# First layer norm with the tokens on the partitions, by transposes there and back

### Which function is being tuned?

```python
def _layernorm(x, axis=-1, eps=1e-05):
    m = jnp.mean(x, axis=axis, keepdims=True)
    v = jnp.var(x, axis=axis, keepdims=True)
    return (x - m) / jnp.sqrt(v + eps)

h = tokens of images * positions                # patch embedding, class token
h = jnp.concatenate([h, text_tree(x_txt)], axis=1)
h = h + attention(_layernorm(h, axis=-1))       # 16 heads of 32, causal
h = h + mixture_of_experts(_layernorm(h, axis=-1))
return h
```

### What does the change do?

The class `Norm` no longer does the first norm. A new set of functions takes four tiles (512 tokens) at a time, 18 groups in all, the last of three tiles. TensorE transposes four tiles of `hT` into one of two PSUM banks (`turn`). VectorE takes bn_stats and bn_aggr of each tile (`stats`), ScalarE the root, VectorE the reciprocal and minus mean times reciprocal (`scales`), and ScalarE writes scale * x + shift, tile by tile, from PSUM to SBUF. TensorE transposes the four tiles back into one of two other banks (`back`) and ScalarE copies them to `xT` (`put`). GpSimd has no part in it. The second norm is as before, with its counts starting from zero.

```diff
--- before.py
+++ after.py
@@ -709,8 +709,83 @@
                         x = xT[:, self.cols(k)]
                         nc.vector.tensor_tensor(x, x, bank[(3, 7)[k % 2]][:, 0:len(self.tiles(k)) * 128], ALU.mult).then_inc(self.done, 1)
 
-        norm1 = Norm(0)
-        norm2 = Norm(1)
+        NT = 4
+        NGROUPS = -(-TILES // NT)
+        x_tok = [work[:, b * NT * 128:(b + 1) * NT * 128] for b in range(2)]
+        at_n = 2 * NT * 128
+        stats_n = work[:, at_n:at_n + 2 * NT * 6].rearrange("p (b t c) -> p b t c", b=2, c=6)
+        meanvar_n = work[:, at_n + 48:at_n + 48 + 2 * NT * 2].rearrange("p (b t c) -> p b t c", b=2, c=2)
+        sd_n, rstd_n, shift_n = (work[:, at_n + 64 + k * 2 * NT:at_n + 64 + (k + 1) * 2 * NT].rearrange("p (b t) -> p b t", b=2)
+                                 for k in range(3))
+        n1_turned, n1_stats, n1_var, n1_sd, n1_rs, n1_scaled, n1_normed, n1_back, n1_done = (sem(n) for n in (
+            "n1_turned", "n1_stats", "n1_var", "n1_sd", "n1_rs", "n1_scaled", "n1_normed", "n1_back", "n1_done"))
+
+        def n1_tiles(g):
+            return range(min(NT, TILES - g * NT))
+
+        def norm1_pe(pe):
+            def turn(g):
+                if g >= 2:
+                    pe.wait_ge(n1_normed, (g - 1) * NT)
+                for j in n1_tiles(g):
+                    t = g * NT + j
+                    last = nc.tensor.transpose(bank[g % 2][:, j * 128:(j + 1) * 128], hT[:, t * 128:(t + 1) * 128], ident[:, :])
+                last.then_inc(n1_turned, 1)
+
+            def back(g):
+                pe.wait_ge(n1_normed, g * NT + len(n1_tiles(g)))
+                if g >= 2:
+                    pe.wait_ge(n1_done, g - 1)
+                for j in n1_tiles(g):
+                    last = nc.tensor.transpose(bank[2 + g % 2][:, j * 128:(j + 1) * 128], x_tok[g % 2][:, j * 128:(j + 1) * 128], ident[:, :])
+                last.then_inc(n1_back, 1)
+            turn(0)
+            turn(1)
+            for g in range(NGROUPS):
+                back(g)
+                if g + 2 < NGROUPS:
+                    turn(g + 2)
+
+        def norm1_dve(dve):
+            def stats(g):
+                n = len(n1_tiles(g))
+                dve.wait_ge(n1_turned, g + 1)
+                for j in n1_tiles(g):
+                    nc.vector.bn_stats(stats_n[:, g % 2, j, :], bank[g % 2][:, j * 128:(j + 1) * 128]).then_inc(n1_stats, 1)
+                dve.wait_ge(n1_stats, g * NT + n)
+                for j in n1_tiles(g):
+                    nc.vector.bn_aggr(meanvar_n[:, g % 2, j, :], stats_n[:, g % 2, j, :]).then_inc(n1_var, 1)
+
+            def scales(g):
+                n = len(n1_tiles(g))
+                dve.wait_ge(n1_sd, g + 1)
+                nc.vector.reciprocal(rstd_n[:, g % 2, 0:n], sd_n[:, g % 2, 0:n]).then_inc(n1_rs, 1)
+                dve.wait_ge(n1_rs, g + 1)
+                nc.vector.scalar_tensor_tensor(shift_n[:, g % 2, 0:n], meanvar_n[:, g % 2, 0:n, 0], -1.0, rstd_n[:, g % 2, 0:n],
+                                               ALU.mult, ALU.mult).then_inc(n1_scaled, 1)
+            stats(0)
+            for g in range(NGROUPS):
+                if g + 1 < NGROUPS:
+                    stats(g + 1)
+                scales(g)
+
+        def norm1_act(act):
+            def put(g):
+                n = len(n1_tiles(g))
+                act.wait_ge(n1_back, g + 1)
+                nc.scalar.copy(xT[:, g * NT * 128:(g * NT + n) * 128], bank[2 + g % 2][:, 0:n * 128]).then_inc(n1_done, 1)
+            for g in range(NGROUPS):
+                n = len(n1_tiles(g))
+                act.wait_ge(n1_var, g * NT + n)
+                nc.scalar.activation(sd_n[:, g % 2, 0:n], meanvar_n[:, g % 2, 0:n, 1], ACT.Sqrt, bias=eps_col[:, :]).then_inc(n1_sd, 1)
+                if g:
+                    put(g - 1)
+                act.wait_ge(n1_scaled, g + 1)
+                for j in n1_tiles(g):
+                    nc.scalar.activation(x_tok[g % 2][:, j * 128:(j + 1) * 128], bank[g % 2][:, j * 128:(j + 1) * 128], ACT.Identity,
+                                         scale=rstd_n[:, g % 2, j:j + 1], bias=shift_n[:, g % 2, j:j + 1]).then_inc(n1_normed, 1)
+            put(NGROUPS - 1)
+        norm2 = Norm(0)
         assert LGROUPS * PER == UNITS
 
 
@@ -952,7 +1027,7 @@
                     p = probs[v][r][:, j * MAIN:(j + 1) * MAIN]
                     nc.gpsimd.tensor_scalar(p, p, rinv[:, n:n + 1], 0.0, ALU.mult, ALU.add).then_inc(norm_done, 1)
             nc.gpsimd.memset(xT[:, TOKENS:], 0.0).then_inc(pad_ready, 1)
-            pool.wait_ge(norm1.done, norm1.over)
+            pool.wait_ge(n1_done, NGROUPS)
             stage(0, slice(0, SEQ))
             stage(1, slice(SEQ, 2 * SEQ))
             nc.gpsimd.memset(xs[:, :, SEQ:], 0.0).then_inc(pad_ready, 1)
@@ -1694,7 +1769,6 @@
             attn_masks_pool(pool)
             patch_pool(pool)
             fill_pool(pool)
-            norm1.pool(pool)
             attn_pool(pool)
             gate_pool(pool)
             norm2.pool(pool)
@@ -1705,7 +1779,7 @@
         @block.scalar
         def _(act):
             tree_act(act)
-            norm1.act(act)
+            norm1_act(act)
             attn_act(act)
             norm2.act(act)
             gate_act(act)
@@ -1721,7 +1795,7 @@
             tree_dve(dve)
             fold_dve(dve)
             dve.wait_ge(cls_done, 1)
-            norm1.dve(dve)
+            norm1_dve(dve)
             attn_dve(dve)
             norm2.dve(dve)
             gate_dve(dve)
@@ -1740,7 +1814,7 @@
             pe.wait_ge(cls_done, 1)
             fold_pe(pe)
             pe.wait_ge(fold_ev, FOLD_EV)
-            norm1.pe(pe)
+            norm1_pe(pe)
             attn_pe(pe)
             pe.wait_ge(resid, IMAGES + 1)
             norm2_gate_pe(pe)
```

### What did one profiled run look like?

The page is one execution under the profiler, slowest core; times in us unless marked ns, Lnnn a source line. Parts: engine busy times, 40 slices in busy tenths (PEclk is TensorE's granted clock), DMA queues, the critical chain, the costliest instruction groups (busy, mean ns, idle before and its releaser), DMA issues.

```text
span 2353.7 us, 68375 instructions
## 1 busy us (share of the span) xinstructions
PE 2009.6 (85%) x19382; PEld 1725.6 (73%) x19383; DVE 1367.3 (58%) x5737; ACT 1321.7 (56%) x4691; POOL 1472.3 (63%) x2265
## 2 busy tenths in 40 slices
PE   3888989999999999999990687777699999999985
PEld 3777767777677677767780566666699999999985
DVE  6777347777776777777229322222466666666655
ACT  1555348877877787778400444544355555555541
POOL 6777447677677677776500577777665655656554
PEclk7999999999999999999755789999899999999999
DMA  7899770000000000000100111111122222222249
GB/s 162 174 178 177 233 278 1 0 0 0 0 0 0 0 0 0 0 0 0 45 1 0 35 52 51 52 52 51 53 68 67 69 67 68 68 67 69 68 127 314
DMA packets 151387, 155.90 MB, mean 66 GB/s; under 512 B 27552, under 2 KB 127708, under 8 KB 149020
## 3 DMA queue, kind: packets, MB, share of 16 engines
q1 hardware_dynamic: 132278, 116.57, 19.5%
q0 software_dynamic: 19072, 38.87, 5.2%
HBM read 91.62 MB, written 63.74 MB: 66 GB/s over the span
## 4 chain that ended last, share of the span: by engine, by line
DVE 26%; PE 24%; issue 21%; POOL 13%; DMA 6%; DVEq 6%; ACT 3%; SPq 1%; POOLq 0%; ACTq 0%
POOL slot_rows L1440 9%; DVE work L1076 5%; PE bank L1494 5%; PE bank L1513 4%; DVEq L1533 4%; ACT work L1004 3%; DVE region L1090 3%; DVE region L1076 3%; PE bank L575 3%; PE bank L799 2%; DVE xT L1541 2%; PE bank L876 2%; DMA xT<-routed_rows 2%; DVE xT L1538 2%; POOL work L531 2%
## 5 line engine op out<-in xcount | busy, mean ns | idle before, releaser
L1571 POOL DMA_INDIRECT routed_rows<-xT x300 | 347.6, 1159 | 246.5 <-DVE xT L1558 155.3
L1523 ACT ACTIVATE xT<-bank,xT 128x128 f32<-128x128 f32 x1200 | 343.2, 369 | 260.9 <-PE bank L1494 260.9
L1440 POOL DMA_INDIRECT slot_rows<-work x288 | 280.1, 973 | 203.6 <-DVE work L1425 124.1
L1534 DVE COPY xT<-region 128x1028 f32 x302 | 213.8, 708 | 215.6 <-issue 200.7
L1494 PE MATMUL bank<-xT 128*128 128x128 f32 x2408 | 333.4, 282 | 0.0
L1513 PE MATMUL bank<-xT 128*128 128x128 f32 x2400 | 317.6, 275 | 0.0
L1494 PEld LDWEIGHTS bank<-xT 128*128 128x128 f32 x2408 | 293.4, 192 | 9.8 <-DVE xT L1541 0.2
L1513 PEld LDWEIGHTS bank<-xT 128*128 128x128 f32 x2400 | 292.8, 192 | 0.0
L953 POOL TENSOR_SCALAR work<-work 128x128 f32<-128x128 f32 x528 | 186.6, 383 | 113.2 <-DVE work L1082 113.2
L953 POOL TENSOR_SCALAR region<-region,work 128x128 f32<-128x128 f32 x512 | 180.9, 383 | 119.5 <-DVE work L1082 119.5
L1015 ACT ACTIVATE work<-work 128x128 f32<-128x128 f32 x528 | 204.4, 389 | 15.5 <-DVE work L1076 14.0
(11 more groups left out here) (253 smaller groups left out, 4397.2 us busy)
## 6 DMA issues: line engine op xcount, KB each, us to landing
region<-in_x_dram SPq DMA_DIRECT2D x192, 196.0 KB
slot_rows<-region SPq DMA_DIRECT2D x16, 1235.0 KB, 21.0
xT<-slot_rows SPq DMA_DIRECT2D x302, 65.0 KB, 1.8
xT<-routed_rows SPq DMA_DIRECT2D x17, 1024.0 KB, 7.7
region<-in_L_ffn_re_w_dram SPq DMA_DIRECT2D x32, 256.0 KB, 5.4
routed_rows<-xT POOLq DMA_INDIRECT x300, 2.7
slot_rows<-work POOLq DMA_INDIRECT x288, 2.3
out_dram<-xT SPq DMA_DIRECT2D x17, 256.0 KB, 5.2
```

The source lines that it names most:

```text
L1440: nc.gpsimd.indirect_dma_start(slot_rows, bass.IndirectOffsetOnAxis(ap=send_to[a][:, k:k + 1], axis=0), send[a][:, k, :], None).then_inc(s ...
L1523: nc.scalar.activation(act_r[u % 2][:, k, :], bank[2 + u % 2][:, k * 128:(k + 1) * 128], ACT.Gelu, bias=tile_w[u % 3][:, 2 * HIDDEN + k:2 ...
L1534: nc.vector.tensor_copy(tile_w[c % 3].unsqueeze(1), expert_w[:, bass.ds(e, 1), :]).then_inc(w_ready, 1)
L1571: nc.gpsimd.indirect_dma_start(routed_rows, bass.IndirectOffsetOnAxis(ap=y_to[u], axis=0), y_row[u], None).then_inc(y_sent[u], 16)
```

### How fast was the old version?

| | before |
|---|---|
| median of 3 runs | 2352.85 us (2349.88 to 2364.41) |
| the profiled execution | 2355.47 us, span 2353.7 us |
| TensorE matmul busy | 2009.6 us (85%) |
| VectorE busy | 1367.3 us (58%) |
| ScalarE busy | 1321.7 us (56%) |
| GpSimd busy | 1472.3 us (63%) |
| mean granted clock of TensorE | 0.938 of full speed |

### What was expected?

The prediction took a serial loop of waits over three engines to bound the first norm: 17 rounds of about 5.1 us, 87 us, plus 3 us filling and draining, 90 us, 34 us more than before, giving 2387 us, range 2367 to 2406 us.

### What happened to the run time?

The kernel now needs 1.3% more time.

| | before | after |
|---|---|---|
| median, first comparison | 2368.56 us (6 runs) | 2392.60 us (6 runs) |
| ratio of the two kernels, 95% interval | | 1.013 (1.0093 to 1.0167) |
| median, second comparison | 2365.49 us (13 runs) | 2393.11 us (10 runs) |
| ratio of the two kernels, 95% interval | | 1.012 (1.0085 to 1.0154) |
| the profiled execution's span | 2353.7 us | 2400.5 us |

The kernel became slower by 1.2 to 1.3%, about 28 us. The ratios are estimated together with their intervals and are not the quotients of the medians, which differ by 24.0 us in the first comparison and by 27.6 us in the second. In the later comparisons, of 13 and of 19 runs, the median of before is 2365 us, not the 2352.85 us of its first three.

A forecast was written before the change was run, and what follows sets the result against it.

The forecast's parts named there:

- The first norm stands alone on the path and its difference goes into the end: First norm: attention cannot begin before its end; its 56.4 us are removed, and the replacement's difference goes straight into the end.
- The loop, one round of 5.1 us, 90 us in all: New first norm: each group costs one full round, engine after engine; 17 rounds are 87 us, filling and draining 3 us.
- The stated lower bound of 4.1 us a round: New first norm: lower bound given for one group's round, estimated at about 5.1 us, with upper bound 6.0 us.
- TensorE's eight transposes, 1.5 us: TensorE's part of a round: eight transposes at 0.144 to 0.224 us each, 1.2 to 1.8 us, taken as 1.5.
- VectorE, statistics, aggregation, reciprocal and shift, about 1.9 us: VectorE's part of a round: four bn_stats about 1.0 to 1.1 us, four bn_aggr about 0.5, reciprocal and shift 0.33.
- ScalarE, four tiles, 1.3 us: ScalarE's normalising in a round: four tiles, each between the copy's 0.25 us and the activation's 0.39 us, 1.3 us.
- Five hand-overs, 0.4 us: Between engines in a round: some five hand-overs by semaphore, by estimate 0.4 us together.
- The root and the copy of the group before fit into the wait: ScalarE in a round: its root and its copy of the group before fit into the wait for the scales.
- The strongest other side, a round of 3.1 us by overlap: New first norm: overlapping instructions give 3.1 us rounds, 18 take 56 us, time stays 2353 us; chance within 1%: 0.17.
- The time, 2387 us: Whole kernel: 2387 us, 1.4% slower, range 2367 to 2406 us; chance 0.79 of slower by over 1%.

### Why was the prediction right, and where its terms were off?

The main cause of the slowdown is a loop of waits that the new first norm closes over three engines. TensorE may transpose group g+1 (`turn`) only when ScalarE has normalised g-1 and so freed its bank, VectorE takes the statistics of g+1 ahead of the scales of g, and ScalarE needs those scales to normalise g. Each group of four tiles thus costs 5.16 us in series, 18 groups 91.9 us, where the old norm took 56.4 us. With VectorE's two steps swapped and nothing else, a round took 3.20 us, the norm 59.8 us, and the kernel 2358.7 us, 0.9969 (0.9943 to 0.9995) of the time of before. With four banks in place of two and VectorE's order kept, the norm took 60.6 us. The Trainium skill (PSUM — Partial Sum Buffer, "Engine vs sequencer instructions") calls the queues of ScalarE and VectorE strictly first in, first out. By that rule the scales cannot pass the statistics in front of them, and the trace agrees, with ScalarE waiting 30.5 us in 17 waits for the scales.

Point by point:

- *The first norm stands alone on the path and its difference goes into the end.* In the main it did: plus 34.4 to 35.6 us in the traces' norm, plus 24 to 28 us in the medians (20 to 36 us by the interval of the second comparison's ratio). The rest is the open difference below.
- *The loop, one round of 5.1 us, 90 us in all.* Measured 5.16 us and 91.9 us. The stated lower bound of 4.1 us a round is lower than the smallest terms named for it, which add up to 4.4 us, and four bn_stats at 0.29 us are 1.16 us, not 1.1.
- *TensorE's eight transposes, 1.5 us.* Mis-sized: 1.97 us. The term had been put between the old norm's and the attention's transposes, and the granted clock of this stretch was 0.50, 1.2 GHz, where the old norm had 0.88. With TensorE's waits filled by matmuls that nobody reads, the clock was 1.00, the eight took 1.09 us, and the norm 77.0 us. The Trainium skill (TensorE: Matmul & The Clock Gate, "What's actually happening") describes a gate that grants half the clock after idleness and all of it after activity; these two traces agree. With VectorE's steps swapped TensorE waited only 1.23 us a round and had 0.52 all the same, so more than idleness may count: the matmuls that were added are not transposes, and which of the two raised the clock is not shown.
- *VectorE, statistics, aggregation, reciprocal and shift, about 1.9 us.* Measured 1.56 us; bn_stats came at 0.22 us each and bn_aggr at 0.10 us, less than the rows of other operations that had stood in for them.
- *ScalarE, four tiles, 1.3 us.* Mis-sized too: 1.50 us, with 0.38 us of busy time a tile, close to the upper bound of 0.39 us that was named. The Trainium skill (ScalarE: Activation LUTs, "What ACT_TABLE_LOAD costs") has 186 ns plus 0.833 ns a column, about 93 ns more for each operand that is a column of scalars, and an overlap of about 93 ns; by these figures a tile of 128 columns with scale and bias is an estimated 0.39 us from start to start, and the trace agrees with 0.38 us.
- *Five hand-overs, 0.4 us.* Only three stand in the loop outside VectorE's own time, 0.13 us together. These four errors (plus 0.47, minus 0.34, plus 0.20, minus 0.27 us) nearly cancel in the round. That the sum came within 0.1 us was luck; the loop itself was foreseen by its waits.
- *The root and the copy of the group before fit into the wait.* They do: with that copy made twice the round stayed at 5.16 us.
- *The strongest other side, a round of 3.1 us by overlap.* Neighbouring instructions of one engine do overlap (a bn_stats lasts 0.284 us and costs 0.22 us), but the engines' shares follow one another. A round of 3.2 us came about only when the loop was opened.
- *The time, 2387 us.* The sum was built on 2352.85 us, the median of three runs. With more runs the kernel before stands at 2365 to 2369 us, which would have put the same plus 34 us at 2399 to 2403 us. Against that the measured slowdown is 7 to 12 us less than the norm's 34.4 to 35.6 us. The two partly cancel at 2392.6 us, so part of the nearness of the predicted time is luck.

That last difference stays open. Every version with the new norm came out better against before than its norm's length says, by 7 to 12 us in those timed six or ten times: plus 3.4 us of norm and minus 7 us of time with the scales first, plus 20.6 us and plus 12 us with TensorE's waits filled. Both traces of before are from runs 10 to 16 us under its median, and a longer norm of before in its ordinary runs, at a lower clock, would explain the sign. TensorE was busy for 51.7 of the 56.4 us there, but no trace of an ordinary run of before shows it. Another candidate lies ahead of the norm: it began at 267.9 and 266.6 us in the two traces of before and at 269.8 to 277.4 us in the six traces with the new norm, after TensorE work that the change doesn't touch. Whether an ordinary run of before also begins its norm that late is not shown either.

### What carries over to other kernels?

When a stage is pipelined over several engines, write down for one round what each engine runs ahead of the instruction that the next one waits for. An engine that starts the next group's work before it finishes this group's small result ties two groups together, and with a ring of two buffers the stage becomes serial although no engine is half busy. The remedy is cheap, the small result first or a deeper ring, and either alone took 31 to 32 us off the 91.9 us stage here. Before costing TensorE's part, look for rows at the clock that the new stage will get: the transposes here ran at the half clock for nearly the whole stage, in the slow order and in the fast one.

### What did the runs show of the hardware?

- In the first norm the clock was higher where TensorE had more work: 0.50 for all of the 92 us with TensorE busy for 35.3 us, 0.52 for the 59.8 us with 34.3 us busy (VectorE's steps swapped, transposes alone), 1.00 for all of the 77 us with 58.9 us busy (matmuls added). It was 0.88 and 0.81 in the old norm, with 51.7 of 56.4 and 53.4 of 57.7 us busy.
- More work did not always mean a higher clock: in the second norm TensorE was busy for 95% and more of the time and was granted only 0.59 to 0.71, differently from run to run, while that unchanged stage took from 86 to 100 us.
- Twenty-eight microseconds lay between single runs of the same kernel (2346 to 2375 us for before in the 19 runs beside the swapped VectorE steps), and the median of its first three runs was 12 us below that of the later ones.
